# One layer of a four-layer float32 network: the next image loaded and normalised inside the block, maxima of three taps in one operation, rolled copies tile by tile

## Time and profile before

| | before |
|---|---|
| time, median of 3 (lowest to highest) | 10797.75 us (10788.62 to 10804.32) |
| profiled execution, its time and its span | 10796.98 us, 10795.2 us |
| busy over the whole span: PE, DVE, ACT, POOL | 72%, 63%, 20%, 44% |
| L1167, convolution matmuls | x1280, mean 616 ns |
| L1170, matmuls that sum the maxima | x1280, mean 596 ns |
| L1194 into sm_top, maxima for TensorE, 128x512 | x640, mean 870 ns |
| L1233, GpSimd's addition, 128x512 | x128, mean 1740 ns |
| L2366, GpSimd's addition in the fourth layer, 128x512 | x128, mean 1046 ns |
| granted TensorE clock, 4304 to 4353 us and 4353 to 4400 us | 0.51 and 1.00 |

### The profile page before, as it was taken

How to read it: one execution, slowest core, us unless ns; L and a number is a source line. 1 busy time by engine, 2 the same in 40 slices (tenths; PEclk the granted TensorE clock), 3 DMA queues, 4 the chain that set the end, 5 groups by cost and what they waited for, 6 DMA issues and landing times. The chain is left out here.

```text
span 10795.2 us, 103424 instructions
## 1 busy us (share of the span) xinstructions
PE 7780.2 (72%) x34407; PEld 4082.4 (38%) x34408; DVE 6770.7 (63%) x9253; ACT 2181.5 (20%) x3180; POOL 4772.3 (44%) x2911
## 2 busy tenths in 40 slices
PE   5777578787656776597948759394879893287887
PEld 5666355555222322232312213131223231166666
DVE  3878312121778887787958769395879795533333
ACT  2444233232101000011101111110111111123232
POOL 0000457674011111187957759395779793021212
PEclk8666578788888888798969879696989896699999
DMA  5334543442332222201001010200110104722222
GB/s 99 63 63 78 158 111 90 110 104 71 74 67 52 57 57 60 63 17 32 1 25 32 16 41 1 56 1 25 32 32 1 32 1 102 140 71 70 75 66 76
DMA packets 643576, 625.65 MB, mean 58 GB/s; under 512 B 129946, under 2 KB 524357, under 8 KB 638104
## 3 DMA queue, kind: packets, MB, share of 16 engines
q1 hardware_dynamic: 603852, 568.06, 23.6%
q0 software_dynamic: 37408, 43.07, 1.6%
q10 hardware_dynamic: 1928, 9.47, 0.3%
HBM read 459.25 MB, written 161.12 MB: 57 GB/s over the span
## 5 line engine op out<-in xcount | busy, mean ns | idle before, releaser
L1677 POOL TENSOR_TENSOR df_work<-df_work 128x1024 f32<-128x1024 f32 (+1 forms) x1280 | 3094.7, 2418 | 704.8 <-DVE df_work L1736 529.7
L1736 DVE TENSOR_TENSOR df_work<-df_pmix,df_x 128x1024 f32<-128x1024 f32 (+1 forms) x1664 | 1891.6, 1173 | 162.3 <-PE df_pmix L1602 151.8
L1602 PE MATMUL df_pmix<-df_work,df_mix 32*128 32x512 f32 x6400 | 1504.9, 671 | 120.7 <-DVE df_work L1736 112.0
L1576 PE MATMUL df_pa<-df_x,df_field_taps 128*114 128x512 f32 x2304 | 1163.1, 625 | 194.7 <-PEq L43 93.1
L1233 POOL TENSOR_TENSOR sm_prod<-sm_prod,sm_raws 128x512 f32<-128x512 f32 x128 | 222.7, 1740 | 1526.1 <-DVE sm_prod L1225 1526.1
L1602 PEld LDWEIGHTS df_pmix<-df_work,df_mix 32*128 32x128 f32 x6400 | 440.7, 190 | 1117.0 <-DVE df_work L1736 787.8
L2366 POOL TENSOR_TENSOR ci_tiles<-ci_tiles,ci_nb 128x512 f32<-128x512 f32 x128 | 133.9, 1046 | 1495.3 <-DMA ci_tiles<-map_x 1495.3
L1590 PE MATMUL df_pspread<-df_fields,df_spread 115*128 115x512 f32 x1536 | 770.9, 640 | 0.0
L1576 PEld LDWEIGHTS df_pa<-df_x,df_field_taps 128*114 128x114 f32 x2304 | 367.1, 179 | 934.4 <-issue 880.6
L1167 PE MATMUL sm_conv<-sm_x,sm_w 128*128 128x512 f32 x1280 | 601.1, 616 | 135.7 <-DVE sm_prod L1225 109.4
L1647 ACT COPY df_work<-df_pspread 128x512 f32<-128x512 f32 x256 | 150.0, 586 | 2520.8 <-PE df_pspread L1590 2520.8
(11 more groups left out here) (472 smaller groups left out, 12680.7 us busy)
## 6 DMA issues: line engine op xcount, KB each, us to landing
ci_tiles<-map_x SPq DMA_DIRECT2D x512, 128.0 KB, 2.7
row_gathered<-arg_x SPq DMA_DIRECT2D x80, 512.0 KB, 11.2
df_x<-map_x SPq DMA_DIRECT2D x18, 2112.0 KB, 21.9
fm_x<-arg_x SPq DMA_DIRECT2D x18, 2080.0 KB, 21.6
in_x<-map_x SPq DMA_DIRECT2D x18, 2048.0 KB, 21.5
sm_x<-map_x SPq DMA_DIRECT2D x16, 2080.0 KB, 21.0
fu_x<-arg_x SPq DMA_DIRECT2D x16, 2048.0 KB
fu_work<-arg_x SPq DMA_DIRECT2D x256, 128.0 KB
```

The costliest lines, as they stand in the source:

```text
L1576: last = nc.tensor.matmul(t.pa[0:FIELDS, :], t.field_taps[:, tap, :], x[:, 1 + 4 * k + ky:5 + 4 * k + ky, 1 + kx:1 + kx + W], start=(tap = ...
L1602: last = nc.tensor.matmul(t.pmix[:, (STEPS * k + j) % 2, i, :], t.mix[part][row:row + STRIP, e, :], t.coefs[row:row + STRIP, part, :], sta ...
L1677: nc.gpsimd.tensor_tensor(acc, acc, product(k, j), ALU.add).then_inc(s["pool_added"], 1)
L1736: nc.vector.tensor_tensor(out, src, shifted(k, row, col, distance, len(which)), ALU.mult).then_inc(s["mix_read"], 1)
```

```diff
--- before.py
+++ after.py
@@ -1070,62 +1070,100 @@
 
 def shifted_maxima(nc, a, scratch):
 
-
-
-    ON_PE = (0, 1, 2, 3, 4)
-    ON_DVE = (5, 6, 7, 8)
-    NQ = 16
-    ROW_BLOCKS = [slice(0, 18), slice(18, 34), slice(34, 50), slice(50, 66)]
+    N_PE = 5
+    NQ, RING, STATS_FROM, FINISH_AT = 16, 3, 3, 12
     with ExitStack() as ctx:
         sb, ps, sem = allocators(nc, ctx)
         WP = W + 4
-        x = sb("sm_x", [P, 66, WP])
-        rolled = sb("sm_rolled", [P, 3, 66, W])
+        images = [sb(f"sm_x{i}", [P, 66, WP]) for i in range(2)]
+        rolled = sb("sm_rolled", [P, RING, 3, 6, W])
         w3 = sb("sm_w3", [P, 5, P])
         w7 = sb("sm_w7", [P, 9])
-        diag = sb("sm_diag", [P, len(ON_PE), P])
+        diag = sb("sm_diag", [P, N_PE, P])
         ident = sb("sm_ident", [P, P])
         pair = sb("sm_pair", [P, P])
-        top = sb("sm_top", [P, 2, len(ON_PE), 512])
-        cand = sb("sm_cand", [P, 3, 512])
+        top = sb("sm_top", [P, 2, 9, 512])
         acc = sb("sm_acc", [P, 512])
         prod = sb("sm_prod", [P, 4, 512])
         raws = sb("sm_raws", [P, 4, 512])
+        shift = sb("sm_shift", [P, 1])
         st = gn_buffers(nc, ctx, "sm")
         conv = ps("sm_conv", [P, 2, 512])
         part = ps("sm_part", [P, 2, 512])
         consts, set_s, diag_s = sem("sm_consts"), sem("sm_set"), sem("sm_diag_s")
+        s = gn_sems(sem, "sm")
+        chain, rolled_s, top_ready, shift_set = (sem("sm_" + n) for n in ("chain", "rolled_s", "top_ready", "shift_set"))
+        conv_done, prod_ready, summed = (sem("sm_" + n) for n in ("conv_done", "prod_ready", "summed"))
+        raw_in = [sem(f"sm_raw_in{k}") for k in range(4)]
+        stored = [sem(f"sm_stored{k}") for k in range(4)]
+
+        def statistics(x, k):
+            last = nc.vector.bn_stats(st["raw"][:, k, :], x[:, 1 + 4 * k:5 + 4 * k, 2:W + 2])
+            if k == NQ - 1:
+                last.then_inc(s["own"], 1)
+
+        def finish_statistics(dve):
+            dve.wait_ge(s["own"], 1)
+            gn_finish(nc, dve, st, s)
+            nc.vector.scalar_tensor_tensor(shift[:], st["mean"][:], -1.0, st["rstd"][:], ALU.mult, ALU.mult).then_inc(shift_set, 1)
+
+        def normalise(act, x, n):
+
+            if n == 0:
+                act.wait_ge(shift_set, 1)
+            pieces = [x[:, 1 + 16 * n:17 + 16 * n, 2:W + 2]]
+            if n == 0:
+                pieces.append(x[C:P, 0:1, 2:W + 2])
+            if n == 3:
+                pieces.append(x[0:C, 65:66, 2:W + 2])
+            for piece in pieces:
+                p0, p1 = (C, P) if n == 0 and piece is not pieces[0] else (0, C) if piece is not pieces[0] else (0, P)
+                nc.scalar.activation(piece, piece, ACT.Identity, scale=st["rstd"][p0:p1, 0:1], bias=shift[p0:p1, 0:1])
         with nc.Block() as block:
             @block.gpsimd
             def _(pool):
                 pool.memset(w3[:], 0.0).then_inc(set_s, 1)
+                for i in range(2):
+                    pool.memset(images[i][:], 0.0).then_inc(set_s, 1)
 
             @block.sync
             def _(sp):
                 sp.dma_start(ident[:], a["ident"]).then_inc(consts, 16)
                 sp.dma_start(pair[:], a["pair"]).then_inc(consts, 16)
-                sp.wait_ge(set_s, 1)
+                sp.wait_ge(set_s, 3)
+                load_with_halo(nc, sp, images[0], scratch["x1"][0], s["loaded"], 2)
                 for h in (0, C):
                     sp.dma_start(w7[h:h + C, :], a["w7"]).then_inc(consts, 16)
                     sp.dma_start(w3[h:h + C, :, h:h + C], a["w3t"]).then_inc(consts, 16)
                 sp.wait_ge(consts, 96)
 
+            @block.tensor
+            def _(pe):
+                pe.wait_ge(consts, 96)
+                gn_tensor(nc, pe, st, s, pair)
+
+            @block.scalar
+            def _(act):
+                gn_scalar(nc, act, st, s)
+                for n in range(4):
+                    normalise(act, images[0], n)
+
             @block.vector
             def _(dve):
                 dve.wait_ge(consts, 96)
-                for n, tap in enumerate(ON_PE):
-                    nc.vector.tensor_scalar(diag[:, n, :], ident[:], w7[:, tap:tap + 1], None, ALU.mult).then_inc(diag_s, 1)
-        s = gn_sems(sem, "sm")
-        chain, normed, rolled_s, top_ready, top_used = (sem("sm_" + n) for n in ("chain", "normed", "rolled_s", "top_ready", "top_used"))
-        conv_done, prod_ready, summed = (sem("sm_" + n) for n in ("conv_done", "prod_ready", "summed"))
-        raw_in = [sem(f"sm_raw_in{k}") for k in range(4)]
-        stored = [sem(f"sm_stored{k}") for k in range(4)]
-        with nc.Fori(0, B) as b:
+                for n in range(N_PE):
+                    nc.vector.tensor_scalar(diag[:, n, :], ident[:], w7[:, n:n + 1], None, ALU.mult).then_inc(diag_s, 1)
+                dve.wait_ge(s["loaded"], 32)
+                for k in range(NQ):
+                    statistics(images[0], k)
+                finish_statistics(dve)
+        clear(nc, [shift_set] + list(s.values()))
+        with nc.Fori(0, B, 2) as first:
+          for image in range(2):
+            b, next_b, x, next_x = (first + image) % B, (first + image + 1) % B, images[image], images[1 - image]
             with nc.Block() as block:
                 @block.sync
                 def _(sp):
-                    load_with_halo(nc, sp, x, scratch["x1"][b], s["loaded"], 2)
-
                     def rows(k, hh):
                         return slice(hh * 64 + 4 * k, hh * 64 + 4 * k + 4)
 
@@ -1138,6 +1176,8 @@
                             sp.wait_ge(summed, k - 3)
                         for hh in range(2):
                             sp.dma_start(raws[hh * C:hh * C + C, k % 4, :].rearrange("p (r w) -> p r w", w=W), scratch["x1"][b][:, rows(k, hh), :]).then_inc(raw_in[k % 4], 16)
+                        if k == 0:
+                            load_with_halo(nc, sp, next_x, scratch["x1"][next_b], s["loaded"], 2)
                         if k >= 2:
                             store(k - 2)
                     store(NQ - 2)
@@ -1147,83 +1187,75 @@
 
                 @block.scalar
                 def _(act):
-                    gn_scalar(nc, act, st, s)
-
-                    for n, rows in enumerate(ROW_BLOCKS):
-                        act.wait_ge(normed, n + 1)
-                        for j in range(3):
-                            nc.scalar.copy(rolled[:, j, rows, 1:W], x[:, rows, 2 * j:2 * j + W - 1])
-                            nc.scalar.copy(rolled[:, j, rows, 0:1], x[:, rows, 2 * j + W - 1:2 * j + W]).then_inc(rolled_s, 1)
+                    def roll(k):
+                        if k >= RING:
+                            act.wait_ge(prod_ready, k - RING + 1)
+                        rows = x[:, 4 * k:4 * k + 6, :]
+                        shifted = bass.AP(rows.tensor, rows.offset, [rows.ap[0], [2, 3], [WP, 6], [1, W - 1]])
+                        wrapped = bass.AP(rows.tensor, rows.offset + W - 1, [rows.ap[0], [2, 3], [WP, 6], [1, 1]])
+                        nc.scalar.copy(rolled[:, k % RING, :, :, 1:W], shifted).then_inc(rolled_s, 1)
+                        nc.scalar.copy(rolled[:, k % RING, :, :, 0:1], wrapped).then_inc(rolled_s, 1)
+                    for k in range(NQ):
+                        roll(k)
+                        if k == FINISH_AT + 1:
+                            gn_scalar(nc, act, st, s)
+                    for n in range(4):
+                        normalise(act, next_x, n)
 
                 @block.tensor
                 def _(pe):
-                    gn_tensor(nc, pe, st, s, pair)
                     for k in range(NQ):
-                        if k % 4 == 0:
-                            pe.wait_ge(normed, k // 4 + 1)
                         if k >= 2:
                             pe.wait_ge(prod_ready, k - 1)
                         for kw in range(5):
                             nc.tensor.matmul(conv[:, k % 2, :], w3[:, kw, :], x[:, 1 + 4 * k:5 + 4 * k, kw:kw + W], start=(kw == 0), stop=(kw == 4))
-                        pe.wait_ge(top_ready, k + 1)
-                        for n in range(len(ON_PE)):
-                            last = nc.tensor.matmul(part[:, k % 2, :], diag[:, n, :], top[:, k % 2, n, :], start=(n == 0), stop=(n == len(ON_PE) - 1))
+                        pe.wait_ge(top_ready, 3 * k + (N_PE + 2) // 3)
+                        for n in range(N_PE):
+                            last = nc.tensor.matmul(part[:, k % 2, :], diag[:, n, :], top[:, k % 2, n, :], start=(n == 0), stop=(n == N_PE - 1))
                         last.then_inc(conv_done, 1)
+                        if k == FINISH_AT:
+                            gn_tensor(nc, pe, st, s, pair)
 
                 @block.vector
                 def _(dve):
-                    nc.vector.memset(x[:, :, 0:2], 0.0)
-                    nc.vector.memset(x[:, :, W + 2:WP], 0.0)
-                    nc.vector.memset(x[0:C, 0, 2:W + 2], 0.0)
```

(65 more changed lines are left out.)

## The result

| | before | after |
|---|---|---|
| time, median (lowest to highest) | 10800.33 us (10788.62 to 10804.32, 4 runs) | 10626.26 us (10620.81 to 10629.52, 4 runs) |
| profiled span | 10795.2 us | 10619.0 us |
| second layer, from the issue of `sm_ident`'s load to that of `df_spread`'s | 1754.8 us | 1554.6 us |
| everything behind it | 6273.2 us | 6297.4 us |

The ratio is 0.984, with a 95% interval of 0.9823 to 0.9857. The second layer lost 200.2 us, and the layers behind it, whose code was not touched, took 24.2 us longer. The two add up, with 0.3 us ahead of the layer, to the 176.2 us between the spans.

A forecast was written before the change was run, and what follows sets the result against it. VectorE was taken to bound the second layer: eight images at 183 us (1464 us) plus 75 us ahead of the loop make 1539 us against 1749 us, saving 210 us: 10588 us, range 10540 to 10650 us.

The forecast's parts named there:

- the overlap: Second layer, each image: load (26.8 us waiting), normalising (6 us) and most of the rolling (2.75 us) leave VectorE's path.
- The tile: VectorE's work per second-layer tile: 5.0 us maxima, 1.1 us stretching, four additions of 0.78, product 0.7; 9.9 us against 10.1.
- The danger named: Second layer's tiles: GpSimd's addition stretches two of three long maxima by 2.6; some 4 us a tile, about 11115 us; slower 0.02.
- TensorE needs about 10 x 0.6 = 6 us a tile: Second layer's tiles: TensorE needs about 6 us a tile, while VectorE takes 10.1 us each.
- the sum: VectorE's time per second-layer image: tiles 158, statistics 9.6, finish 5, rolled copies 2.7, end 6.6; 182, taken as 183 us.
- The block ahead of the loop: Before the second layer's loop: fills 25 us, load 27, statistics 10, finish 4, normalising 9; about 75 us added.

## Why the prediction was right in its direction and 38 us short

The main cause of the measured 174 us is that loading and normalising the next image left VectorE's path. Before, VectorE waited 6.6 us for the end of each block and then spent 49.6 us at the image's start, 26.8 of them waiting for the load. After, what stands between two images is 9.0 us of waiting; the statistics (9.5 us) and their finish (5.3 us) have moved among the tiles. With load, statistics and normalising put back at the start of each block, and everything else of the change kept, the kernel took 10839.6 us, more than the 10800 us before the change, and the second layer 215 us more than with the overlap. The overlap is also what the forecast of 10588 us rested on; the measured 10626.26 us lies inside its range of 10540 to 10650. Of the 38 us between the two, 10 lie in the layer (200 us won there instead of 210) and 24 behind it. The remaining 4 us are within the spread of single executions (10620.81 to 10629.52 us).

**The tile was foreseen well.** The prediction said 9.9 us a tile, three maxima of 1.67 us each and four additions in a row instead of interleaved ones. Measured were 9.94 us, and 5.1 us for three undisturbed maxima. Six fewer starts win 0.42 us a tile, and the additions in a row cost most of it back (before, the first two followed after 0.66 us, among maxima; after, all four take 0.77 to 0.79 in a row). With nine short maxima in the new order the kernel took 10669.0 us, 43 us more.

**GpSimd's addition holds VectorE up by as much as before.** The danger named was that the long maxima would be stretched by their whole length. They are not: three take 6.17 us beside GpSimd and 5.10 us without it, 1.07 us more; before, five short ones took 4.17 against 3.06 us. It is GpSimd's operation that grew, from 1740 to 2492 ns in the mean (1772 to 2838 in the median), and no wait of VectorE names it. The single instructions show an order: at 3898.15 us the first long maximum took 1.76 us, GpSimd's addition, begun 0.05 us behind it, 2.83, and the second maximum 2.82; the third took 1.75 again. Before, the same sequence was 0.69, 1.77, 1.76 and 0.68 us. So the addition's growth of 1.07 us is that of one maximum (0.60 to 1.67 us from start to start), as if it waited for the maximum under way and then held up the next by its own length. That is read from the durations; no run took the two engines apart.

**The step that failed inside the layer: "TensorE needs about 10 x 0.6 = 6 us a tile".** It counted ten matmuls a tile, five for the convolution and five for the weighted sum, as the program writes them. But the profile has 1280 records of each of the two lines in 128 tiles, ten a tile for the convolution and ten more for the weighted sum. At 0.43 us from start to start (4.3 us for ten, from 3917.30 to 3921.59 us, in a stretch of granted clock 1.00), TensorE needs 8.6 us of the tile's 9.9. With so little to spare it can't make up for a hold. The change puts its two matmuls for the statistics ahead of tile 13, where it stood still for 11.4 us, and VectorE then waited 3.3 us at tile 13 and 3.5 us at tile 15, 56.3 us over the eight images. Neither was in the sum. With those two matmuls behind tile 13 instead, and ScalarE's square root one tile later, both waits vanished and the kernel took 10561.5 us, 65 us less. Against these waits stand some four tiles an image whose maxima ran beside no addition of GpSimd, at 5.1 instead of 6.2 us, which the sum did not count off: an image took 185.9 us, where 183 were forecast, 23 us over eight images.

**The block ahead of the loop was over-sized.** The forecast let the new block, which zeroes both buffers and loads and normalises the first image, add 75 us. From the first load to the first rolled copy the layer now has 67.9 us, and had 6.6 us to the first image's block before, so it added 61 us. The two fills on GpSimd, estimated at 25 us, took 14.7. This hid 14 of the 23 us.

**The step that was left out: the layers behind have the same code, so they take the same time.** They took 24.2 us more. Half of it is the fourth layer's loop. Its TensorE code is 1722 instructions long in the compiled program, and lies 672 instructions further back than before the change. Before, it fetched no instructions after its first turn; after, 61 pieces in seven turns, and a turn took 179.35 instead of 177.30 us. With 24 idle matmuls put ahead of the second layer's loop, which bring the code back to nearly its old place modulo 256 instructions, the fetches stopped, a turn took 177.55 us and the kernel 10611.65 us, and the layers behind the second took 12.3 us less. In three more kernels, with this code 657 or 672 instructions further back than before the change, 61 or 62 pieces were fetched again. The Trainium skill, Runtime: NRT & Kernel Launch, section "Instruction fetch mechanics", gives TensorE a store of 128 KiB, 2048 instructions, filled in blocks of 16 KiB, 256 instructions. By it, as an estimate, 1722 instructions are 6.7 blocks, which touch seven or eight of them by where they begin. The traces agree with blocks of that size (61 pieces, 1.00 MB), fetched again in one position and kept in another. Counted from the start of the compiled program, the loop begins at 0.87 of a block before the change and at 0.50 after it and touches eight blocks either way, so the count of blocks does not by itself tell the two positions apart. That the store in one of them lacks room for one block ahead is only argued: that the position decides is shown, how it does is not.

The other ten microseconds, in the third layer (4514.7 to 4524.2 us), are not explained. Moving all five engines' code back to its old places, modulo 256 instructions, brought the other engines' fetches there from 129 pieces back to 113 (110 before the change) and left that layer at 4526.6 us.

## What to carry to other kernels

Count an engine's work per tile from the group's count divided by the tiles, for each line, and from the time from start to start, before calling it free: here a halved count hid an engine that needs 87% of the tile. When work for the next image is put into this one's loop, place each engine's share behind the work that it could already do, since an engine that waits for another holds back everything behind it in its program, as TensorE did here for 11.4 us. Behind a change of code length look for instruction fetches in loops that were not touched; 24 idle matmuls, put where TensorE waited anyway, brought 12 us back in the layers behind, and the kernel's median fell by 15 us.

## What the hardware showed that was not expected

- A loop of 1722 TensorE instructions ran without one fetch after its first turn with its code in one position, and fetched eight or nine pieces of 16 KB in every turn with it in another. The first load of a turn then landed after 2.8 us instead of 1.7, and a turn took 2 us longer.
- GpSimd's addition beside VectorE's maxima grew from 1740 to 2492 ns in the mean when the maxima became three times as long, while what VectorE lost stayed at 1.1 us. It took 1.26 us where it met no maximum.
- Behind a standstill of 11.4 us, ten matmuls of TensorE took 6.9 us instead of 4.5; the granted clock was 0.77 in the stretch from 3908 to 3924 us and 0.99 in the one from 3924 to 3943 us. A long standstill was not needed for it: at 3832.58 us ten took 6.3 us behind only 2.0 us of idle time, at a granted clock of 0.74, and 4.6 us behind the same idle time a tile earlier.
